# One DMA transpose of all rows in every second group, in place of one of half the rows in each, in a graph network's score stage

### Which function is being tuned?

```python
x_l = (x @ Wl + bl).reshape(n, H, C)          # H = 4 heads, C = 32
x_r = (x @ Wr + br).reshape(n, H, C)
e = (ea_f @ We).reshape(-1, H, C)
m = jax.nn.leaky_relu(x_l[src_f] + x_r[dst_f] + e, NEG_SLOPE)
alpha = jnp.einsum('ehc,hc->eh', m, att)       # the scores
amax = jax.ops.segment_max(alpha, dst_f, num_segments=n)
aexp = jnp.exp(alpha - amax[dst_f])
asum = jax.ops.segment_sum(aexp, dst_f, num_segments=n)
alpha = aexp / (asum[dst_f] + 1e-16)
out = jax.ops.segment_sum(x_l[src_f] * alpha[..., None], dst_f, num_segments=n)
```

### Which lines change?

One transpose now covers all 49 row tiles of a column block, and SP begins it in the even groups alone; the save of the same block follows in the odd group, behind that group's store of gathered rows. The buffer `turns` has two parts of 6272 columns in place of four of 3200, and there are two pairs of semaphores in place of four. The number of bytes transposed and saved is the same.

```diff
-        s_turn = [sem(f"s_turn{j}") for j in range(RING)]
-        s_saved = [sem(f"s_saved{j}") for j in range(RING)]
+        s_turn = [sem(f"s_turn{j}") for j in range(2)]
+        s_saved = [sem(f"s_saved{j}") for j in range(2)]
...
-        PARTS = ((0, TILES // 2 + 1), (TILES // 2 + 1, TILES))
-        MOSTT = PARTS[0][1] * P
-        turns = big[:, 0:RING * MOSTT // 2].bitcast(H16).rearrange("p (j c) -> p j c", j=RING)
+        turns = big[:, 0:TW].bitcast(H16).rearrange("p (j c) -> p j c", j=2)
...
-        rows_at = RING * MOSTT // 2
+        rows_at = TW
...
             def save(i, j):
-                a, z = PARTS[j % 2]
                 sp.wait_ge(s_turn[j], i * 16 + 16)
-                sp.dma_start(turned[bass.ds(i * (2 * P) + j // 2 * P, P), a * P:z * P], turns[:, j, 0:(z - a) * P]).then_inc(s_saved[j], 16)
+                sp.dma_start(turned[bass.ds(i * (2 * P) + j * P, P), :], turns[:, j, :]).then_inc(s_saved[j], 16)
 
             with sp.Fori(0, CT // 2) as i:
                 for j in range(RING):
-                    a, z = PARTS[j % 2]
                     next_row(i, j)
-                    sp.wait_ge(s_saved[j], i * 16 + 16)
-                    sp.dma_start_transpose(turns[:, j, 0:(z - a) * P].rearrange("p (o c) -> p o c", o=1),
-                                           adj[a * P:z * P, bass.ds(i * (2 * P) + j // 2 * P, P)]).then_inc(s_turn[j], 16)
+                    if j % 2 == 0:
+                        sp.wait_ge(s_saved[j // 2], i * 16 + 16)
+                        sp.dma_start_transpose(turns[:, j // 2, :].rearrange("p (o c) -> p o c", o=1),
+                                               adj[:, bass.ds(i * (2 * P) + j // 2 * P, P)]).then_inc(s_turn[j // 2], 16)
                     sp.wait_ge(s_gath[j], i * (16 * U) + 16 * U)
                     sp.dma_start(gathered[bass.ds(i * (RING * P) + j * P, P), :].rearrange("p (u f) -> p u f", u=U), msg[:, j, :, :]).then_inc(s_store[j], 16)
-                    save(i, j)
+                    if j % 2:
+                        save(i, j // 2)
```

More of the change, by code:

```diff
@@ L267, in build @@
         halves = big[:, HALFAT:HALFAT + HALVES * SWEEPS[0] * P // 2].bitcast(H16).rearrange("p (j c) -> p j c", j=HALVES)
-        PARTS = ((0, TILES // 2 + 1), (TILES // 2 + 1, TILES))
-        MOSTT = PARTS[0][1] * P
-        turns = big[:, 0:RING * MOSTT // 2].bitcast(H16).rearrange("p (j c) -> p j c", j=RING)
+        turns = big[:, 0:TW].bitcast(H16).rearrange("p (j c) -> p j c", j=2)
         SAVED = 16 * (CT // 2) + 16
-        assert CT % 2 == 0 and CT // 2 <= ROUNDS and RING * MOSTT // 2 <= EXT0
+        assert CT % 2 == 0 and CT // 2 <= ROUNDS
         LEAD = RING - 1
-        rows_at = RING * MOSTT // 2
+        rows_at = TW
         row_in = big[:, rows_at:rows_at + U * P].bitcast(H16).rearrange("p (k e) -> p k e", k=2)
@@ L509, in _ @@
             sp.wait_ge(s_kept_sum, 16)
-            for j in range(RING):
+            for j in range(2):
                 sp.sem_inc(s_saved[j], 16)
```

### Where does the old version spend its time?

How to read it: one execution, slowest core, us unless ns; L and a number is a source line. 1 busy time by engine, 2 the same in 40 slices (tenths; PEclk the granted TensorE clock), 3 DMA queues, 4 the chain that set the end, 5 groups by cost and what they waited for, 6 DMA issues and landing times.

```text
span 5634.0 us, 59587 instructions
## 1 busy us (share of the span) xinstructions
PE 3155.7 (56%) x18327; PEld 2965.9 (53%) x18328; DVE 2758.5 (49%) x3804; ACT 1580.4 (28%) x2670; POOL 2030.6 (36%) x1982
## 2 busy tenths in 40 slices
PE   1300000009999999633333333167389999599697
PEld 0300000009989999632233223156289789589597
DVE  8300000024454444566667667888944244544345
ACT  0000000005645456200000000033266356356365
POOL 2777666750000000277777777256300000200300
PEclk9999999999999999855555555589799999799898
DMA  9700000008858588299999999257268178478685
GB/s 354 283 1 16 1 1 2 1 0 264 265 169 275 176 279 275 72 256 251 255 250 255 254 253 255 65 149 213 86 219 276 62 227 277 141 247 285 190 282 182
DMA packets 904091, 1037.25 MB, mean 184 GB/s; under 512 B 394307, under 2 KB 654361, under 8 KB 903878
## 3 DMA queue, kind: packets, MB, share of 16 engines
q1 hardware_dynamic: 811474, 890.08, 53.2%
q0 software_dynamic: 56208, 63.97, 4.8%
q10 hardware_dynamic: 36196, 80.53, 3.7%
HBM read 720.66 MB, written 233.37 MB: 169 GB/s over the span
## 4 chain that ended last, share of the span: by engine, by line
PE 43%; another core or an unknown queue 16%; DVE 12%; SPq 11%; issue 9%; DMA 6%; ACT 2%; DVEq 1%; POOL 0%; ACTq 0%; POOLq 0%
PE banks L939 35%; SPq L535 8%; DMA gathered<-work 5%; PE banks L862 4%; DVE work L1524 1%; DVE work L1401 1%; PE banks L1017 1%; SPq L514 1%; DVE Z L1323 1%; PE banks L884 1%; ACT X L689 1%; DVE big L1539 1%; DMA big<-cells 1%; DVE V L1132 1%
## 5 line engine op out<-in xcount | busy, mean ns | idle before, releaser
L939 PE MATMUL banks<-wides,rows 128*128 128x384 f32 (+2 forms) x11040 | 2028.6, 344 | 151.3 <-issue 65.9
L939 PEld LDWEIGHTS banks<-wides,rows 128*128 128x128 f32 x11040 | 1948.9, 189 | 225.3 <-issue 71.2
L645 POOL DMA_INDIRECT work<-tab,stage x832 | 882.7, 1061 | 1433.0 <-ACT stage L794 1141.8
L1284 DVE CAST wides<-big 128x768 fp32r<-128x768 f16 (+3 forms) x1429 | 811.3, 569 | 1176.0 <-PE banks L939 1067.9
L719 ACT CAST wides<-big 128x768 fp32r<-128x768 f16 (+2 forms) x1037 | 832.1, 804 | 674.2 <-PE banks L939 563.2
L619 POOL DMA_INDIRECT cells<-queue_i x784 | 786.2, 1003 | 309.1 <-issue 296.4
L989 PE MATMUL banks<-V,work 128*128 x1664 | 385.8, 424 | 802.1 <-issue 691.8
L989 PEld LDWEIGHTS banks<-V,work 128*128 128x128 f32 x1664 | 356.7, 325 | 831.1 <-issue 831.0
L671 POOL DMA_INDIRECT V<-tab,nodei x100 | 97.8, 978 | 1204.2 <-DMA tab<-X 879.7
L884 PE MATMUL banks<-work 128*128 128x50 f16 x784 | 92.7, 278 | 673.7 <-issue 609.9
L884 PEld LDWEIGHTS banks<-work 128*128 128x128 f16 x784 | 73.1, 149 | 693.2 <-issue 624.4
(11 more groups left out here) (298 smaller groups left out, 2933.1 us busy)
## 6 DMA issues: line engine op xcount, KB each, us to landing
big<-cells SPq DMA_DIRECT2D x490, 416.0 KB
big<-cells SPq DMA_DIRECT2D x441, 384.0 KB
big<-turned SPq DMA_DIRECT2D x300, 384.0 KB
gathered<-work SPq DMA_DIRECT2D x104, 512.0 KB
work<-gathered SPq DMA_DIRECT2D x104, 512.0 KB, 4.4
big<-turned SPq DMA_DIRECT2D x100, 416.0 KB
cells<-work ACTq DMA_DIRECT2D x98, 416.0 KB, 15.0
turned<-big SPq DMA_DIRECT2D x50, 800.0 KB
```

Source lines behind the costliest of these rows:

```text
L645: pool.indirect_dma_start(msg[:, j, u, :], None, tab[0][:, :], bass.IndirectOffsetOnAxis(ap=stage[:, j * U + u:j * U + u + 1].bitcast(U32) ...
L939: last = pe.matmul(banks[:, 4 * (w % 2) + j, 0:(z - a) * P], rows2[:, s, part * D:(part + 1) * D], wides[:, q % QUEUE, (a - start) * P:(z ...
L1284: dve.tensor_copy(wides[:, (2 * m + 1) % QUEUE, 0:(z - a) * P], halves[:, m % HALVES, a * P:z * P]).then_inc(s_wided, 1)
```

### How fast was the old version?

| | |
|---|---|
| time before, median of 3 runs | 5673.02 us (5667.77 to 5698.64) |
| the profiled execution's own time | 5635.86 us |
| its span | 5634.0 us |
| score stage, groups with a transpose | about 2390 to 3540 us of the span |
| score stage, 2960 to 3540 us: busy PE / DVE / ScalarE / GpSimd | 186.48 / 400.56 / 11.34 / 427.26 us of 580 |
| DMA engines' busy share there, and what they moved | 1.01, 255 GB/s |

### Faster or slower?

The kernel now needs 1.1% more time.

The kernel after takes 5738.68 us (median of 4 runs, 5735.28 to 5744.47) against 5674.64 us before (4 runs): a ratio of 1.0106, 95% interval 1.0075 to 1.0137, so 64 us slower by the medians and 60 us by the ratio. The profiled execution after has a span of 5733.5 us.

The account below looks back on a forecast made before the run. The prediction took SP's loop to bound even groups and DVE's work odd ones: 16.3 + 8.4 = 24.7 us a pair against 22.4, +2.3 times 50, +115 us: 5788, rounded to 5785 us, 8 in 10 between 5690 and 5840.

Parts of the forecast that it names:

- The limiting loop runs through SP's queue: row load, transpose, store, landing, one-hot.: Chain of waits through SP, closed by the next row load waiting for DVE's one-hot: one turn takes 11.20 us.
- The odd group saves only 2.8 us, since DVE's floor is 8.44 us.: Odd group without transpose: DVE's own work limits it at 8.44 us, so it saves 2.8 us, not the whole 5.
- The issue grows in proportion to the rows, by 5.1 us, and the even group with it.: Even group's transpose on SP's queue: issue grows from 5.04 us by about 5.1, so the group takes 16.3 us.
- A pair took 22.4 us before.: Two groups of the kernel before, at 11.20 us a turn: 22.4 us, against 24.7 forecast after the change.
- The save costs nothing.: Save moved into the odd group behind the store, where its transpose has long landed: counted as nothing.
- GpSimd has enough time.: GpSimd's eight gathers need up to 11.1 us a group, running ahead through four slots: 24.7 us a pair is enough.
- The rival: Transpose issue mostly fixed cost: even group near 11.2 us, GpSimd limits, 1.4 us saved a pair, about 5600 us; faster: 0.17.

### Why was the prediction right in its direction and too high in its size?

**Main cause.** The change costs time because it lengthens every second group by more than the other can give back. All 49 row tiles of a column block now stand ahead of one store of gathered rows, and DVE ends its group only when that store has landed: in the mean over the stage the even group grows from 11.50 to 15.72 us (+4.2). The odd group is freed of its transpose but can't go below DVE's own work, and falls only to 8.68 us (-2.8). A pair takes 24.39 us in place of 23.01, which times 50 is 69 us; the timed kernels differ by 64 us, ratio 1.0106 (1.0075 to 1.0137).

**How it divides.** With the placement alone changed, transposes of 25 and 24 tiles both in the even group and all else as before, the kernel was slower by 0.53% (0.25 to 0.80), about 30 us. With the same two transposes, but one save for the whole column block in place of one for each half, it was slower by 0.28% (0.14 to 0.43), about 16 us. So some 15 to 30 us are the placement. The rest, half or more, is the length of the single transpose: from its start to the next one-hot it takes 14.23 us, while 25 and 24 tiles behind each other take 12.9 us, three parts 12.85 us, and 48 and 1 tiles 14.57 us. The division is rough, as the first of these intervals is as wide as the loss it stands for.

**Step by step.**

- *The limiting loop runs through SP's queue: row load, transpose, store, landing, one-hot.* Right. In the rows read, DVE idles 6.88 us for the store in the even group, where in the kernel before it idled 3.11 us.
- *The odd group saves only 2.8 us, since DVE's floor is 8.44 us.* Right: it falls by 2.8 us, from 11.50 to 8.68 us in the mean, and ahead of the next one-hot DVE idles only behind its own reduction. That the number fits so well is partly luck, as both ends were taken 0.2 to 0.3 us too low: the odd groups take 8.43 and 8.93 us in turn, with 0.26 and 0.76 us of idle time, and the forecast had seen the shorter kind.
- *The issue grows in proportion to the rows, by 5.1 us, and the even group with it.* Wrong in size, and this is the whole miss. The issue grew by 3.1 us, from 5.01 to 8.12 us, and two transposes behind each other hold SP for the same 8.1 us. In part of its place 1.3 us came that I hadn't counted: the one-hot follows the store's issue by 5.65 us instead of 4.38, and this is due to the length. The group grew by 4.2 us in the mean where 5.1 were forecast, by two errors of opposite sign, which is luck. The 0.9 us that are left, times 50, are 45 us: forecast 115 us, less 45, is 70 us, against 69 in the trace and 64 measured.
- *A pair took 22.4 us before.* Too low: I took one quiet turn, which is the median (11.20 us), but the mean over the 100 groups is 11.50 us, a pair 23.0 us. It made little of the miss, as the even group was built on the same 11.2 us: with 11.50 in both places the forecast would have been about 100 us, and with the odd group's 8.68 us as well about 114 us, so the two cancel.
- *The save costs nothing.* Right where the change puts it, some 8 us ahead of the next transpose: with two transposes in the even group, one save for the block and a save for each half give the same groups, 14.68 and 14.65 us. It isn't so in general: with half transposes in each group and the save of the whole block 3.2 us ahead of one of them, that transpose held SP for 7.33 us in the median, the other for 4.57, and the kernel was 1.9% slower than the one before.
- *GpSimd has enough time.* Right: it is no link of the chain of waits shown for the kernel after, and from 2600 to 3500 us it waits 82.1 us for ScalarE to free a slot, against 20.5 us before.

The rival, that a transpose is mostly a fixed cost, is refuted by a kernel with 37 and 12 tiles, where the 12 hold SP for 1.34 us, and by one with three transposes behind each other, which hold it for 8.59 us where one of all the rows holds it for 8.12.

The Trainium skill (*DMA: Bandwidth & Descriptors*, Queues, rings and completion order) says that each DMA engine consumes a ring's descriptors in order, and that the semaphore's increment lands only after all earlier writes of that engine. The trace agrees in part: the one-hot follows the store's issue by 5.65 us behind 49 tiles and by 4.38 behind 25 or 24. But behind 25 and 24 tiles in a row, with the same bytes ahead, it follows by 4.36 us, so the order alone doesn't give the 1.3 us. When the store was put ahead of the transpose in the even group, DVE's wait there vanished in the rows shown (0.34 us) and reappeared in the next group (5.06 us), with the kernel still 0.65% (0.45 to 0.85) slower than the one before. The same page (Bandwidth) advises to batch DMAs to 1 MiB or more, on measurements of plain loads. For these transposes the measurement decides otherwise: from the start to the one-hot one of 1568 KB took 1.3 us longer than two of 800 and 768 KB.

**What stays open.** Why a long transpose is slower isn't settled. In its later part the DMA engines were busy and moved mostly 98 to 200 GB/s, where two shorter ones moved more: from 5.6 to 11.3 us behind the start, 7.4 of 15 slices of 0.375 us lie below 200 GB/s with 49 tiles, 7.1 with 48 and 1, and 2.5 to 3.4 with two or three parts. No view shows what held them. Nor is it shown where between 25 and 48 tiles this begins, since the kernel with 37 tiles also had its save close ahead.

### What carries over to other kernels?

Merging work of two turns of a loop into one pays only if the relieved turn can use what it is given: look up its floor in turns that have no such work at all (here 8.4 to 8.9 us), and add the two turns apart. Size a turn by its mean over the whole stage, on both sides. Here medians mislead: the odd groups take 8.43 and 8.93 us in turn, so that their median falls on the one or the other, and the groups before have some long ones. The sum 15.81 + 8.93 less twice 11.20 would make the loss 117 us, and the means make it 69.

Don't take an issue time as proportional to the rows without a second size: 12, 24, 37 and 49 tiles held the queue for 1.35, 4.57, 7.94 and 8.12 us, and the 37 also had a large write close ahead. In a loop like this one, try DMA transposes in pieces, and keep large plain writes away from their start: the same bytes took 1.3 us less in two pieces, and a write of 1568 KB 3.2 us ahead went with 7.33 us of held queue in place of 4.57.

### What did the runs show of the hardware that was unexpected?

- A transpose of 49 row tiles (6272 x 128, fp16) takes 14.23 us from its start to the one-hot that the store behind it releases; as 25 + 24 tiles 12.9 us, as 17 + 16 + 16 tiles 12.85 us, as 48 + 1 tiles 14.57 us.
- The time for which a transpose holds its queue depends on what was issued ahead of it: 24 tiles with no save close ahead took 4.57 us in the median, 25 tiles 3.2 us behind a save of 1568 KB 7.33 us. 49 tiles took 8.1 us behind a save that was 8 us old (7.2 to 9.1 us), but 9.57 us right behind a store (2.4 to 14.5 us).
- The mean busy share of the DMA engines doesn't go with the kernel's time: it was 1.01 before, 0.94 after and 0.92 with the placement alone, at 253, 239 and 248 GB/s (2600 to 3500 us), and the kernel with the highest share was the fastest of the three.
